# A graph layer on one core: 15 node tiles of the normalization go to GpSimd, the first edge loads move ahead of the last table store, and x is read again after the last product

## The edit

POOL does the scale, shift and clip of the last 3, 3, 3, 0, 3, 2 and 1 tiles of the seven chunks, and ACT the others. ACT casts the second part of the chunk before ahead of the first part of this one, instead of behind it. SP asks for the first three edge blocks (320 KB each) ahead of the last chunk's table stores. The second reading of x is issued after the last apply into the memory of `parts`, in two halves; before, it was issued from the second to last block on into slots of `edge_rows` and `gathered`.

```diff
+POOL_SHARE = (3, 3, 3, 0, 3, 2, 1)
+POOL_IDS_AT = 3
...
+FIRST_EDGES = 3
...
-X1 = (SUBS - 2, ((0, 12), (12, 34)))
-X2 = (SUBS - 1, ((34, 40), (40, 48), (48, NT)))
...
+        def pool_tiles(c):
+
+            return CHUNKS[c][1] - POOL_SHARE[c], CHUNKS[c][1]
...
+        x_again = parts[:, :, :, :].rearrange("p t a f -> p (t a f)").bitcast(FP32)
+        x_again = x_again[:, 0:NT * F].rearrange("p (t f) -> p t f", t=NT)
...
             for c in range(NCH):
+                if c == NCH - 1:
+                    sp.wait_ge(ids_t, 6)
+                    for n in range(FIRST_EDGES):
+                        load_edges(n)
                 sp.wait_ge(parts_ready, c + 1)
...
             sp.wait_ge(flag_ready, 1)
-            sp.wait_ge(ids_t, 6)
...
-                sp.wait_ge(subs_done, X1[0])
-                x_loads(X1[1], x_back[0])
-                sp.wait_ge(subs_done, X2[0])
-                x_loads(X2[1], x_back[1])
+                sp.wait_ge(applied, STEPS)
+                sp.wait_ge(tail_gathered, 16 * TJ)
+
+
+            sp.wait_ge(h_stored, 16 * (NCH + 1))
+            half = NT // 2
+            sp.dma_start(x_again[:, 0:half, :], x_tiles(x, 0, half)).then_inc(x_back[0], 16)
+            sp.dma_start(x_again[:, half:NT - 1, :], x_tiles(x, half, NT - 1)).then_inc(x_back[1], 16)
+            sp.dma_start(x_again[0:NLAST, NT - 1, :], x[(NT - 1) * P:N, :]).then_inc(x_back[1], 16)
...
+            def scale_tiles(c):
+
+                t0, t1 = pool_tiles(c)
+                pool.wait_ge(scale_ready, c + 1)
+                for t in range(t0, t1):
+                    last = pool.tensor_scalar(h[:, t, :], h[:, t, :], rstd[:, t:t + 1], shift[:, t:t + 1], ALU.mult, ALU.add)
+                last.then_inc(pool_scaled, 1)
+                pool.wait_ge(pool_scaled, pool_chunks(c))
+                pool.tensor_scalar(h[:, t0:t1, :], h[:, t0:t1, :], 0.0, None, ALU.max).then_inc(pool_h_ready, 1)
+            for c in range(POOL_IDS_AT):
+                scale_tiles(c)
             pool.wait_ge(dst_rel, 1)
             pool.wait_ge(falls_ready, 1)
...
             pool.tensor_tensor(src_f, src_f, dst_f, ALU.add).then_inc(ids_ready, 1)
+            for c in range(POOL_IDS_AT + 1, NCH):
+                scale_tiles(c)
...
-                for t in range(*CHUNKS[c]):
+                for t in range(CHUNKS[c][0], pool_tiles(c)[0]):
                     last = act.activation(h[:, t, :], h[:, t, :], ACT.Relu, bias=shift[:, t:t + 1], scale=rstd[:, t:t + 1])
                 last.then_inc(h_ready, 1)
-                act.wait_ge(h_ready, c + 1)
-                act.copy(parts[:, slice(*CHUNKS[c]), 0, :], h[:, slice(*CHUNKS[c]), :]).then_inc(hi_ready, 1)
                 if c == 0:
                     copy_wt()
                 else:
                     second_part(c - 1)
+                act.wait_ge(h_ready, c + 1)
+                act.wait_ge(pool_h_ready, pool_chunks(c))
+                act.copy(parts[:, slice(*CHUNKS[c]), 0, :], h[:, slice(*CHUNKS[c]), :]).then_inc(hi_ready, 1)
...
                 if g == 0:
-                    dve.wait_ge(x_back[0], 32)
-                if t1 > X2[1][0][0]:
-                    dve.wait_ge(x_back[1], 48)
+                    dve.wait_ge(x_back[0], 16)
+                if t1 > NT // 2:
+                    dve.wait_ge(x_back[1], 32)
```

More of the change, by code:

```diff
@@ L39 @@
 NCH = len(CHUNKS)
+POOL_SHARE = (3, 3, 3, 0, 3, 2, 1)
+POOL_IDS_AT = 3
+assert len(POOL_SHARE) == NCH and all((n == 0) == (c == POOL_IDS_AT) for c, n in enumerate(POOL_SHARE))
 CH = max(t1 - t0 for t0, t1 in CHUNKS)
@@ L105 @@
 FB = 4
-XHOMES = ((0, 12, "edges", J), (12, 40, "rows", 0), (40, 48, "edges", J + 12), (48, NT, "rows", 28))
-XG = 28 + NT - 48
-X1 = (SUBS - 2, ((0, 12), (12, 34)))
-X2 = (SUBS - 1, ((34, 40), (40, 48), (48, NT)))
-assert NT == 49 and ESLOTS == J == 5 and SUBS % ESLOTS == 1 and GSLOTS == 5 and GATHERS % GSLOTS == 1
 def gnn_program(nc, x, src, dst, edge, W, b, out):
@@ L191, in gnn_program, with pool_chunks @@
         turn_ps = ctx.enter_context(nc.psum_tensor("turn_ps", [P, 512], FP32))
+        def pool_tiles(c):
+            return CHUNKS[c][1] - POOL_SHARE[c], CHUNKS[c][1]
+        def pool_chunks(c):
+            return sum(n > 0 for n in POOL_SHARE[:c + 1])
         def rest(c):
@@ L212, in gnn_program @@
         own_done, own_ready = sem("own_done"), sem("own_ready")
+        pool_scaled, pool_h_ready = sem("pool_scaled"), sem("pool_h_ready")
         h_stored = sem("h_stored")
@@ L335, in _, with load_edges @@
                 load_indices(i)
+            def load_edges(n):
+                e0 = sub_at(n)[0] * SUB
+                sp.dma_start(edge_rows[:, n % ESLOTS, :], edge[e0:e0 + SUB, :].rearrange("(p j) f -> p (j f)", j=J)
+                             ).then_inc(edges_in[n % ESLOTS], 16)
             for c in range(NCH):
+                if c == NCH - 1:
+                    sp.wait_ge(ids_t, 6)
+                    for n in range(FIRST_EDGES):
+                        load_edges(n)
                 sp.wait_ge(parts_ready, c + 1)
@@ L343, in _ @@
             sp.wait_ge(flag_ready, 1)
-            sp.wait_ge(ids_t, 6)
             general = sp.value_load(flag[0:1, 0:1], min_val=0, max_val=1)
[L346 to L351, removed]
             with sp.If(general):
+                sp.wait_ge(edges_in[0], 16)
                 def load(step, n, g_in):
@@ L363, in _ @@
                             load(step, v * GSTEPS + step, g_in[k])
-                sp.wait_ge(sums_ready, 1)
-                x_loads(X1[1], x_back[0])
-                x_loads(X2[1], x_back[1])
             with sp.Else():
@@ L371, in _ @@
                         sp.wait_ge(subs_done, n - ESLOTS + 1)
-                    e0 = sub_at(n)[0] * SUB
-                    sp.dma_start(edge_rows[:, n % ESLOTS, :], edge[e0:e0 + SUB, :].rearrange("(p j) f -> p (j f)", j=J)
-                                 ).then_inc(edges_in[n % ESLOTS], 16)
+                    if n >= FIRST_EDGES:
+                        load_edges(n)
                     if n % SPS == 0 and 2 <= n // SPS + 1 < STEPS:
                         load_indices(n // SPS + 1)
-                sp.wait_ge(subs_done, X1[0])
-                x_loads(X1[1], x_back[0])
-                sp.wait_ge(subs_done, X2[0])
-                x_loads(X2[1], x_back[1])
+                sp.wait_ge(applied, STEPS)
[5 more added lines that the diff above has]
+            sp.dma_start(x_again[0:NLAST, NT - 1, :], x[(NT - 1) * P:N, :]).then_inc(x_back[1], 16)
             for g, (t0, t1) in enumerate(groups):
@@ L833, in _ @@
                 dve.wait_ge(last_sum, g + 1)
-                dve.scalar_tensor_tensor(out=hg, in0=hg, scalar=0.0, in1=x_again(t0, t1)[0:rows, :, :],
+                dve.scalar_tensor_tensor(out=hg, in0=hg, scalar=0.0, in1=x_again[0:rows, t0:t1, :],
                                          op0=ALU.max, op1=ALU.add).then_inc(out_ready, 1)
```

## The program it belongs to

```python
def _L0_gnn_ref(node_features, edge_features, src, dst, W, b):
    agg_src = jax.ops.segment_sum(node_features[src], dst, num_segments=N_NODES)
    agg_edge = jax.ops.segment_sum(edge_features, dst, num_segments=N_NODES)
    h = jnp.concatenate([node_features, agg_src, agg_edge], axis=1)
    h = h @ W.T + b
    return jax.nn.relu(h)

h = jnp.maximum(_layernorm(x, axis=-1), 0.0)      # x: 6250 x 128 f32
x = x + _L0_gnn_ref(h, edge_attr_128, src, dst, L0_gnn_W, L0_gnn_b)
return x                                           # 100000 edges, sorted by dst; edge_attr 100000 x 128 f32
```

## The kernel as it stood

| what | value |
|---|---|
| time, median of 3 runs | 684.04 us (683.74 to 684.7) |
| profiled execution | 682.84 us, span 681.0 us |
| PE busy | 603.6 us (89%) |
| POOL busy | 460.0 us (68%) |
| DVE busy | 394.8 us (58%) |
| ACT busy | 310.9 us (46%) |
| POOL gathers (L452) | 455, 440.0 us busy, mean 967 ns, 168.6 us idle before them |
| chain that ended last | POOL 56%, issue 19%, PE 13%, ACT 5%, DMA 4%, DVE 2% |
| DVE busy in the first six slices of 17 us, tenths | 8 8 5 5 5 3 |
| granted PE clock in the first eight slices, tenths | 9 9 8 6 5 7 9 9 |

### Its profile

One profiled execution on the slowest core, in us unless ns is written; L12 is line 12 of the kernel. 1 busy time (PEld: TensorE's weight loads), 2 busy tenths in 40 slices (PEclk: granted clock), 3 DMA queues, 4 the chain that ended last, 5 costly groups with the idle time before them and its releaser, 6 DMA issues.

```text
span 681.0 us, 22507 instructions
## 1 busy us (share of the span) xinstructions
PE 603.6 (89%) x7838; PEld 548.6 (81%) x7838; DVE 394.8 (58%) x1484; ACT 310.9 (46%) x444; POOL 460.0 (68%) x473
## 2 busy tenths in 40 slices
PE   0674999999999999999989999999999998989996
PEld 0233898898888888889889888888888987888896
DVE  8855536636656466565564665646646556366346
ACT  2992534535345444454453544535445444344300
POOL 7303777777777777777777777777777777777500
PEclk9986579999999999999999999999999999899999
DMA  9247556656656666666665665566656656556654
GB/s 246 53 139 248 145 148 176 176 155 175 178 159 170 166 176 177 157 178 161 172 176 157 177 175 161 168 162 176 179 157 174 163 171 176 140 173 176 169 135 134
DMA packets 81662, 113.26 MB, mean 166 GB/s; under 512 B 23607, under 2 KB 53407, under 8 KB 81547
## 3 DMA queue, kind: packets, MB, share of 16 engines
q1 hardware_dynamic: 59173, 65.85, 32.7%
q0 software_dynamic: 21904, 44.88, 25.5%
q10 hardware_dynamic: 470, 1.06, 0.6%
HBM read 103.75 MB, written 8.00 MB: 164 GB/s over the span
## 4 chain that ended last, share of the span: by engine, by line
POOL 56%; issue 19%; PE 13%; ACT 5%; DMA 4%; DVE 2%; DVEq 1%; POOLq 0%; SPq 0%; ACTq 0%
POOL gathered L452 56%; PE apply_ps L1014 4%; ACT h L494 2%; PE win_ps L981 2%; DMA gathered<-h_table,gather_idx 2%; PE count_ps L1071 2%; PE count_ps L1072 2%; DMA h<-x 1%; PE count_ps L999 1%; ACT parts L497 1%; PE win_ps L987 1%; PE count_ps L861 1%; DMA h_table<-parts 1%; ACT counts L550 1%; ACT parts L478 0%
## 5 line engine op out<-in xcount | busy, mean ns | idle before, releaser
L452 POOL DMA_INDIRECT gathered<-h_table,gather_idx x455 | 440.0, 967 | 168.6 <-issue 166.5
L550 ACT CAST counts<-count_ps 128x600 f32 (+1 forms) x325 | 231.1, 711 | 319.8 <-PE count_ps L999 307.0
L1014 PE MATMUL apply_ps<-counts,parts 128*128 128x140 bf16 (+1 forms) x3822 | 293.9, 216 | 16.1 <-DVE acc L761 6.4
L1014 PEld LDWEIGHTS apply_ps<-counts,parts 128*128 128x128 bf16 x3822 | 246.5, 100 | 43.0 <-issue 15.5
L981 PE MATMUL win_ps<-hot,edge_rows 128*128 128x64 f32 x1560 | 256.2, 281 | 7.7 <-DMA edge_rows<-edge_attr 7.7
L981 PEld LDWEIGHTS win_ps<-hot,edge_rows 128*128 128x128 f32 x1560 | 219.7, 198 | 11.0 <-issue 7.9
L776 DVE TENSOR_TENSOR counts<-counts,count_ps 128x50 f32 x299 | 112.3, 376 | 185.1 <-ACT counts L550 168.0
L999 PE MATMUL count_ps<-hot_code,hot_lo 128*128 128x325 bf16 x650 | 148.8, 311 | 16.9 <-DVE counts L776 14.6
L743 DVE TENSOR_SCALAR hot_code<-iota_h,code_t 128x650 bf16<-128x650 f16 x325 | 132.7, 408 | 0.1
L742 DVE TENSOR_SCALAR hot_lo<-iota_h,lo_t 128x128 bf16<-128x128 f16 x325 | 87.8, 270 | 3.0 <-PE count_ps L999 3.0
L987 PE MATMUL win_ps<-hot,gathered 128*128 128x64 bf16 x1365 | 78.5, 194 | 3.4 <-DMA gathered<-h_table,gather_idx 3.3
(11 more groups left out here) (104 smaller groups left out, 204.5 us busy)
## 6 DMA issues: line engine op xcount, KB each, us to landing
edge_rows<-edge_attr SPq DMA_DIRECT2D x156, 320.0 KB
gathered<-h_table,gather_idx POOLq DMA_INDIRECT x455
h_table<-parts SPq DMA_DIRECT2D x5, 768.0 KB
out<-h SPq DMA_DIRECT2D x12, 256.0 KB
h<-x SPq DMA_DIRECT2D x5, 512.0 KB, 9.8
edge_rows<-x SPq DMA_DIRECT2D x1, 768.0 KB, 5.4
h_table<-parts SPq DMA_DIRECT2D x1, 576.0 KB
edge_rows<-x SPq DMA_DIRECT2D x1, 512.0 KB
```

The lines of the kernel that those rows point to most:

```text
L452: pool.indirect_dma_start(gathered[:, slot, j, :], None, h_dram, bass.IndirectOffsetOnAxis(ap=gather_idx[:, g, j:j + 1], axis=0)).then_inc ...
L550: act.copy(o.rearrange("p (a q) w -> p a q w", a=2), count_ps[:, 2 * (k % 2):2 * (k % 2) + 2, 0:HALF].rearrange("p a (q w) -> p a q w", w= ...
L1014: last = pe.matmul(apply_ps[:, 0:n], parts[:, m // PARTS, m % PARTS, :], counts[:, i % 2, m // PARTS, 0:n], start=m == 0, stop=m == NT * P ...
```

## A guess before measuring

POOL's 455 indirect gathers, about 1.25 us each, set the end; the first waits for the last h_table store. Prologue (within 1 us either way) and edge loads (3.8 us) gave +4, the tail +2: +6, 690 us, range 685 to 694.

## On the chip

The edit hardly moved the run time (+0.42%).

The changed kernel took 686.64 us (median, 683.27 to 690.14) against 684.04 us of the kernel before (680.35 to 687.21) in the same comparison: 0.42% slower, ratio 1.0042 with a 95% interval from 1.0024 to 1.006. The profiled execution of the changed kernel took 688.06 us (span 686.3), 1.4 us over its median, and that of before 1.2 us under its own. So the two profiles lie 5.2 us apart where the medians lie 2.6 apart, and their differences must not be read as the whole effect.

A forecast was written before the change was run, and what follows sets the result against it.

The forecast's parts named there:

- POOL's gathers pace the loop: Loop: POOL's 455 indirect gathers, following one another at about 1.25 us, set the kernel's end.
- One for one: Start of the loop: moving the last h_table store, which the first gather waits for, moves the end by the same amount.
- The edge loads: End of the prologue: three 320 KB loads queue ahead of the last h_table stores, putting 3.8 us before the store POOL awaits.
- the edges' early arrival buys nothing: Start of the loop: edges landing sooner gain nothing, since POOL paces the loop.
- The prologue: Before the gathers: the parts are ready between 1 us earlier and 1 us later.
- a ring: Prologue: each chunk runs ACT, TensorE, ACT, because the first part's cast stands behind the previous chunk's second-part cast (1.01 us).
- ACT's 6 us: Prologue: scaling an eight-tile chunk drops from 3.18 us to about 2.0, sparing ACT about 6 us over 15 tiles.
- The tail: After the last apply: reading x late starts VectorE near 661 instead of 655.81; most is caught up, leaving about +2 us.

## Afterwards

### Why the prediction was right in direction and wrong in size

The main cause of the measured +0.42%: two parts of the change, the three edge loads ahead of the last table stores and the new order of ACT's casts, delay the first gather and cost 0.62% together (with both undone the ratio to the kernel before falls from 1.0042 to 0.998, 4.2 us), and a third part, the late reading of x, gives 0.38% of it back (ratio 0.9962 when it is made alone). POOL's tiles alone change nothing that can be measured (1.0011, interval 0.9985 to 1.0038).

- **That POOL's gathers pace the loop and the first gather's start is carried to the end** was right in the main. In the profiles of all eight kernels the last gather starts 575.8 to 579.4 us after the first, whatever the first did. "One for one" was too strict: in the profiles of before and after the first gather moved by 7.1 us, the last by 6.7, and the last apply's sum by 5.1. TensorE has work of its own left after the last gather, and how much differs by execution; in the kernel before it is busy for 92 to 95% of each 100 us of the loop, so it is not far from setting the pace itself.
- **The edge loads** were forecast at 3.8 us, from 960 KB at the rate at which SP had issued the x loads. They cost 3.1: from the last cast to the first gather it is 9.8 to 10.0 us in the three profiles with the early loads and 6.8 to 6.9 in the five without. The size was nearly right, but the forecast counted the queue alone. In the changed kernel about 1.6 us of it is SP, still issuing the loads when the last parts are ready, and 1.5 us the store's longer landing (5.93 us instead of 4.41). In time the loads cost 3.2 us between two kernels that differ by them alone and have the old cast order (684.62 and 681.38), and 1.4 with the new order, there with overlapping intervals. That the edges' early arrival buys nothing was right: TensorE's first product came 7.9 to 8.9 us after the last cast with the early loads and 7.2 to 7.5 without.
- **The prologue** (when all parts are ready) was forecast within 1 us either way. The ground was that what ACT saves is lost again in a ring: ACT casts a first part, TensorE forms the residue from it, and ACT waits for the residue to cast the second part. The ring is there: in the changed kernel ACT waits 8.1 us for residues, before the change never (5.3 us with the edge loads put back and the new order kept). In the profile of the changed kernel the parts are ready 4.0 us later, with slow residues (4.6 us instead of 2.2) on the ring, where the old order hid them behind the casts. Two other profiles with the same order, one of them with TensorE kept busy by extra matmuls, lost 0.7 and 1.4 us. In time the order cost 1.2 us with the early edge loads and 2.4 without, neither clear of noise by itself. So this term was too small. In the profiles its size goes with how fast the residues run; that this is what it costs in the median is not shown, for with TensorE kept busy the first gather came 2.8 us earlier than in the changed kernel, and the time stayed at a ratio of 1.0059.
- **Where ACT's 6 us went**: ACT's busy time did fall by 5.8 us. In the changed kernel the 8.1 us of waiting for residues take their place. With the old order and POOL's tiles ACT waits 4.0 us for POOL, and 2.2 for an operation of VectorE, which took 2.79 us beside POOL's postponed index work. Nothing is left for the chain.
- **The tail is the step that failed.** The prediction gave the late reading of x +2 us; made alone it is 2.6 us faster (ratio 0.9962, interval 0.9942 to 0.9981). Two things were wrong. VectorE did start late, as forecast, but its groups then follow at 1.33 us, not 1.45, and nearly all of the delay is caught up: it costs 0.2 to 0.7 us in five of the six profiles with late x (2.0 in one). And the early reading, which the change takes away, was put at nothing, without a reason. It put 3.1 MB of x into the queues while the last gathered rows were on their way: the two gathers for the tail edges landed 7.0 and 7.1 us after their issue with early x, and 2.4 to 3.0 with late x. In the kernel with early x and POOL's tiles the last rows of the loop landed 7.51 us after their issue, TensorE idled 3.49 us, and its last apply ran at a lower granted clock (7.71 us instead of 6.54). From the last gather's issue to the last apply's sum it was 14.4 and 16.3 us in the two profiles with early x, and 11.4 to 13.1 in the six with late x.

So the sum should have been 4.2 us for edges and order, about 0.8 or nothing for POOL's tiles, and 2.6 off for x: +2.4, and +2.9 measured by the ratio. The direction was right by the edge loads. That 686.64 us lies inside the forecast 685 to 694 owes something to luck: the new order, put at nothing, added a part of what the tail took away. What is argued and not shown: that TensorE's wait for the last rows explains all of the 2.6 us. The profile of the kernel before shows late landings of the tail's gathers but no such wait, in an execution that was 1.2 us faster than its median.

### What to carry to other kernels

A transfer that is asked for sooner goes into a queue, and what stands behind it there may be the one transfer that the critical engine waits for: order a queue by who needs what first, not by when a buffer is free. The engine that issues it is a queue too: here half of the delay was SP's own time. Work moved off an engine is worth something only if that engine's waits do not grow by as much, so look at the waits of the engine relieved, and at what the taker now does later. A transfer that seems free because nobody waits for it can still be paid by another that shares its queues; "no wait" in one profile is not proof, if that execution was a fast one.

### What the runs showed of the hardware

- One pair of TensorE's f32 residue matmuls, the first of the second chunk, took 1.13 us in one execution and 2.08 us in another of the same prologue program, about the factor between TensorE's two clock levels. Around the slow residues of the fourth chunk, for which TensorE had waited 4.66 us, the granted clock read 0.50, the lower level (1.2 GHz), from 40 to 44 us of the changed kernel. For the slow ones of the first two chunks the stretches read 1.00, so there the durations tell it and the clock column does not.
- A VectorE operation on 128x8 elements took 2.79 us instead of 0.17 beside a POOL operation of 2.88 us, and ended with it. In the kernel before, two others of its kind took 0.72 and 0.32 us, and ended with an operation of POOL's too.
- With 3.1 MB of loads of SP in the queues, gathers that POOL issued took 7.0 to 7.1 us to land, instead of 2.4 to 3.0.
- POOL needs 702 ns for the scale and shift of one tile of 128x128 f32, and 1.16 us or more for the clip of three tiles. ACT takes about 0.4 us a tile for all of it.
